# Two-block transformer kernel on 8 cores: the opening by tile, causal masks written first in 32-row tiles, mean-free norms, and a new order on every engine

**Trace summary.** One profiled execution on the slowest core, in us unless ns is written; L12 is line 12 of the kernel. 1 busy time (PEld: TensorE's weight loads), 2 busy tenths in 40 slices (PEclk: granted clock), 3 DMA queues, 4 the chain that ended last, 5 costly groups with the idle time before them and its releaser, 6 DMA issues.

```text
span 74.2 us, 1906 instructions; the slowest of 8 cores (73.5 to 74.2 us)
## 1 busy us (share of the span) xinstructions
PE 66.9 (90%) x674; PEld 50.8 (68%) x674; DVE 52.1 (70%) x169; ACT 42.7 (58%) x125; POOL 31.9 (43%) x55
## 2 busy tenths in 40 slices
PE   4999997589999999999998999999988999999970
PEld 4997585378477735768764765775756689999960
DVE  0192588995899984809889654538899997758470
ACT  3944199996301019697239479975565587339200
POOL 5878300000999899988000330021021734435230
PEclk9999999999999999999999999999999999999999
DMA  0979750038040620000000000000000000000201
GB/s 7 253 97 330 258 67 13 0 123 301 18 141 0 215 72 4 9 0 9 9 0 0 4 0 9 0 0 0 0 0 0 0 0 9 0 4 0 70 25 46
DMA packets 3481, 3.89 MB, mean 52 GB/s; under 512 B 464, under 2 KB 2832, under 8 KB 3472
## 3 DMA queue, kind: packets, MB, share of 16 engines
q1 hardware_dynamic: 3328, 3.64, 17.3%
q10 hardware_dynamic: 144, 0.13, 0.5%
HBM read 1.90 MB, written 0.26 MB: 29 GB/s over the span
## 4 chain that ended last, share of the span: by engine, by line
PE 44%; DVE 34%; ACT 11%; issue 5%; POOLq 1%; POOL 1%; DVEq 0%
DVE a_nmax L681 16%; PE bank_d L833 6%; ACT probs L521 5%; PE bank_a L826 3%; PE bank_a L981 3%; ACT q_exp L491 3%; DVE m_nmax L728 2%; ACT m_exp L548 2%; PE bank_c L1062 2%; PE bank_d L1062 1%; DVE q_nmax L628 1%; PE bank_d L1044 1%; PE bank_b L981 1%; PE bank_c L930 1%; PE bank_d L930 1%
## 5 line engine op out<-in xcount | busy, mean ns | idle before, releaser
L435 POOL TENSOR_TENSOR p_rstd<-p_mv,power 128x1 f32<-128x1 f32 x4 | 2.4, 608 | 14.5 <-DVE p_mv L720 14.5
L425 POOL TENSOR_SCALAR W_neg<-W_sb,W_nthr 128x512 f32<-128x512 f32 x2 | 4.0, 2011 | 10.4 <-DVE W_nthr L606 10.4
L681 DVE TENSOR_REDUCE a_nmax<-bank_c 128x2 f32<-128x512 f32 (+1 forms) x7 | 4.8, 683 | 1.3 <-PE bank_c L935 1.2
L833 PE MATMUL bank_d<-ones 128*128 128x128 f32 x20 | 4.6, 429 | 1.0 <-DVE ones L594 1.0
L833 PEld LDWEIGHTS bank_d<-ones 128*128 128x128 f32 x20 | 4.3, 331 | 1.0 <-DVE ones L594 1.0
L445 POOL TENSOR_TENSOR z_rstd<-z_mv,power 128x1 f32<-128x1 f32 x4 | 2.2, 548 | 6.1 <-DVE z_mv L773 6.1
L681 DVE TENSOR_REDUCE a_nmax<-bank_b 128x2 f32<-128x512 f32 (+1 forms) x7 | 4.6, 678 | 0.0
L843 PE MATMUL bank_a<-ones 128*128 128x128 f32 x24 | 3.6, 279 | 1.0 <-DVE kq_parts L660 1.0
L521 ACT ACTIVATE probs<-bank_d 128x512 f32<-128x512 f32 x7 | 4.0, 594 | 0.6 <-PE bank_c L954 0.6
L521 ACT ACTIVATE probs<-bank_a 128x512 f32<-128x512 f32 x6 | 3.6, 597 | 1.1 <-PE bank_a L963 1.1
L981 PE MATMUL bank_a<-probs,v_head 128*32 128x128 f32 x128 | 4.1, 275 | 0.1
(11 more groups left out here) (260 smaller groups left out, 230.6 us busy)
## 6 DMA issues: line engine op xcount, KB each, us to landing
strips<-kq_parts SPq DMA_DIRECT2D x6, 256.0 KB, 2.6
W_sb<-in_W SPq DMA_DIRECT2D x1, 512.0 KB, 6.7
pfV_sb<-in_pfV SPq DMA_DIRECT2D x1, 320.0 KB, 7.2
pfKT_sb<-in_pfKT SPq DMA_DIRECT2D x1, 256.0 KB, 6.2
out<-x_out SPq DMA_DIRECT2D x4, 64.0 KB, 1.6
KT_sb<-in_KT SPq DMA_DIRECT2D x1, 192.0 KB, 3.2
V_sb<-in_V SPq DMA_DIRECT2D x1, 192.0 KB, 5.3
x_in<-in_x SPq DMA_DIRECT2D x1, 128.0 KB, 2.6
```

Source lines behind the costliest of these rows:

```text
L425: nc.gpsimd.tensor_scalar(W_neg[:, i, :], W_sb[:, i, :], W_nthr[:, i:i + 1], 1.0, ALU.is_lt, ALU.mult)\
L435: nc.gpsimd.tensor_tensor(s.p_rstd[:, t:t + 1], s.p_mv[:, t, 1:2], power[:, 0:1], ALU.pow)\
L681: nc.vector.tensor_reduce(s.a_nmax[:, t, g, js[0]:js[-1] + 1], bank_of(s, f"row{u}", g)[:].rearrange("p (a b) -> p a b", a=len(js)), axis= ...
L833: mm(A.d[:, 0:P], ones[:], ones[:], start=True, stop=True)
```

**Starting point.**

| | before |
|---|---|
| time, median of 3 (lowest to highest) | 75.98 us (75.89 to 75.99) |
| span of the profiled execution | 74.2 us, cores 73.5 to 74.2 us |
| PE / PE weight load busy | 66.9 us (90%) / 50.8 us (68%) |
| DVE busy | 52.1 us (70%) |
| ACT busy | 42.7 us (58%) |
| POOL busy | 31.9 us (43%) |
| chain that ended last | PE 44%, DVE 34%, ACT 11%, issue 5% |
| granted TensorE clock | 1.00 in every slice |

**Computes.**

```python
# x: (16, 256, 128); EMB = 128; 16 heads of 8; N = 128; fK, fV: (512, 128)
def pattention(x, K, V):
    a = softmax(EMB ** -0.5 * einsum('btc,nc->btn', x, K), axis=-1)
    return einsum('btn,nc->btc', a, V)

def attn(x, qK, qV, kK, kV, vK, vV, pK, pV, fK, fV):
    x_in = x
    h = layer_norm(x)
    q, k, v = pattention(h, qK, qV), pattention(h, kK, kV), pattention(h, vK, vV)
    o = causal_sdpa(to_heads(q), to_heads(k), to_heads(v))     # 16 heads, mask = tril
    x = pattention(merge(o), pK, pV) + x_in
    return pattention(layer_norm(x), fK, fV) + x

def ffn(x, W1, b1, W2, b2):                                    # W quantised to -1, 0, 1
    h = relu(x @ quantize(W1).T + b1)
    return h @ quantize(W2).T + b2

x = x + layernorm(attn(layernorm(x), ...))
out = x + layernorm(ffn(layernorm(x), ...))
```

**Patch.** Opening: each tile has its own steps, B's tile 0 first; k and q of a tile share a bank; the transposed h is copied out by VectorE instead of ScalarE; the stacks are 12 DMAs of a tile each instead of 6, one of them issued by ScalarE. Masks: built for 32 partitions and spread by three DMAs, written into the bank by 16 matmuls of 32 rows ahead of the scores. Norms: pV and fV lose their row means once, so y1 and y2 have no mean; the variance is one multiply-and-sum, and x2 is kept without its mean (GpSimd adds it again). Fillers are 8 at the start and 30 later (10 and 24 before). The orders of all engines and the bank uses are new. The diff, cut to its core:

```diff
+    EPS_Q = EPS * EPS / (1.0 + EPS)
+    SCALE_Q = SCALE * (1.0 + EPS) ** -0.5
 # sync: stacks by tile
-    def stack(s, slot, parts):
-        sp.dma_start(s.strips[slot::SLOTS].bitcast(F32), s.kq_parts[:, parts, :].bitcast(F32))
+    def spread_masks():
+        sp.wait_ge(*pool_prep.at("col_mask"))
+        for g in range(1, G):
+            sp.dma_start(masks[STRIP * g:STRIP * (g + 1)], masks[0:STRIP]).then_inc(masks_spread, 16)
+    def stack_low(s, t, i):
+        sp.wait_ge(*s.dve_low.at(f"low{t}"))
+        parts = (slice(1, 3), slice(0, 4, 3))[i]
+        sp.dma_start(s.strips[1 + i::SLOTS, :, :, t * P:(t + 1) * P].bitcast(F32),
+                     s.kq_parts[:, parts, t * P:(t + 1) * P].bitcast(F32)).then_inc(s.stacked[t], 16)
 # gpsimd
+    def centre_V(i):
+        pool.wait_ge(*pool_means.at("nmean"))
+        for s in (A, B):
+            pool.wait_ge(*s.dve_prob.at("q1"))
+        a, n = ((0, 1), (1, KC))[i]
+        nc.gpsimd.tensor_tensor(pfV_sb[:, a:a + n, :], pfV_sb[:, a:a + n, :],
+                                pfV_nmean[:, a:a + n].unsqueeze(2).broadcast_to([P, n, C]), ALU.add)
+    def keep_x2(s, t):
+        pool.wait_ge(*s.dve_tail[t].at("x2"))
+        nc.gpsimd.tensor_scalar(s.x2[:, t, :], s.x2_ln[:, t, :], s.q_mv[:, t, 0:1], 1.0, ALU.add, ALU.mult)
 # vector
+    def v_means():
+        dve.wait_ge(pf_loaded, 32)
+        nc.vector.tensor_reduce(pfV_sum[:], pfV_sb[:], axis=AX.X, op=ALU.add)
+    def qkv_lnT(s, t):
+        dve.wait_ge(*s.pe_h.at(f"T{t}"))
+        nc.vector.tensor_scalar(s.hT[:, tile(t)], tile_bank(s, t, "h_T")[:, 0:P], SCALE_Q, None, ALU.mult)
+    def square_mean(square, rows, mean):
+        return nc.vector.tensor_tensor_reduce(square, rows, rows, 1.0 / C, EPS, ALU.mult, ALU.add, mean)
     def proj_y(s, t): ...
-        nc.vector.bn_stats(s.tail_stats[:, 0, t, 0:6], s.y1[:, t, :])
-        nc.vector.bn_aggr(s.p_mv[:, t, :], s.tail_stats[:, 0, t, :])
-    def proj_ln(s, t):
-        centre(s.f_ln[:, t, :], s.y1[:, t, :], s.p_mv, t)
+    def proj_var(s, t):
+        square_mean(s.y1_sq[:, t, :], s.y1[:, t, :], s.p_var[:, t:t + 1])
     def mix_y(s, t): ...
-        bn_stats, bn_aggr; mix_centre: centre(s.y2_ln[:, t, :], s.y2[:, t, :], s.m_mv, t)
+    def mix_var(s, t):
+        square_mean(s.y2_sq[:, t, :], s.y2[:, t, :], s.m_var[:, t:t + 1])
     def mix_ln(s, t):
-        scale_add(s.x2[:, t, :], s.y2_ln[:, t, :], s.m_rstd, t, s.x_in[:, t, :]); bn_stats; bn_aggr
+        scale_add(s.x2_ln[:, t, :], s.y2[:, t, :], s.m_rstd, t, s.h_ln[:, t, :])
+    def z_var(s, t):
+        square_mean(s.x2_sq[:, t, :], s.x2_ln[:, t, :], s.z_var[:, t:t + 1])
 # tensor
+    def causal(heads, which):
+        for i in range(G):
+            for g in range(G):
+                at = slice(STRIP * g, STRIP * (g + 1))
+                unit = ident_bf[at, at].unsqueeze(1).broadcast_to([STRIP, heads[g].shape[1], STRIP])
+                mm(heads[g][:, :, STRIP * i:STRIP * (i + 1)], masks[at, which, i, :], unit,
+                   start=i == 0, stop=False, skip_group_check=True)
+    def row_masks(s, u):
+        t, js = ROW_QUADS[u]
+        pe.wait_ge(*dve_prep.at("ident_bf"))
+        pe.wait_ge(masks_spread, 16 * (G - 1))
+        for g in range(G):
+            await_bank(s, f"row{u}", g)
+        causal([bank_of(s, f"row{u}", g)[:].rearrange("p (a b) -> p a b", a=len(js))[:, :, t * P:(t + 1) * P]
+                for g in range(G)], 0)
     def row(s, u):
-        pe.wait_ge(s.stacked, 16 * STACKS)
+        for earlier in range(t + 1):
+            pe.wait_ge(s.stacked[earlier], 16 * STACKS)
         for n, j in enumerate(js):
             for g in range(G): ...
-        pe.wait_ge(*pool_prep.at("row_mask"))
-        for g in range(G):
-            mm(heads[:, :, t * P:keys], ident_bf[:], row_mask[:, 0:len(js), :], start=False, stop=True)
     def col(s, u): ...                       # the same: col_masks(s, u) ahead of the scores
-        for g in range(G):
-            mm(bank_of(s, f"col{u}", g)[:], ident_bf[:], col_mask[:].rearrange("p a b -> p (a b)"), ...)
 # orders, TensorE's
-    (row, A, 0), (row, A, 1), (max_T, A, 0), (row, A, 2), (v, B), (col, A, 0), (max_T, A, 1), (row, B, 0), ...
-    (up, A, 1, 1), (up, B, 0, 0), (down, A, 1), (z_T, B, 1), (up, B, 0, 1), (up, B, 1, 0), (up, B, 1, 1),
-    (down, B, 0), (down, B, 1)
+    (kq, A, 0), (kq_T, A, 1), (row_masks, B, 0), (v, A), ..., (row, B, 0), (kq_T, B, 1), (v, B), ...,
+    (row_masks, A, 0), (row, A, 0), ..., (max_T, B, 0), ..., (row_masks, A, 1), (row, A, 1), ...
+    (z_T, A, 1), (down, B, 0), (up, A, 1, 0), (down, A, 0), (up, A, 1, 1), (z_T, B, 1), (down, A, 1),
+    (up, B, 1, 0), (up, B, 1, 1), (down, B, 1)
```

More of the change, by code:

```diff
@@ L86, in build_block @@
         ones = sb("ones", [P, P])
[L87 to L88 removed]
+        masks = sb("masks", [P, 2, G, P], BF16)
         power = sb("power", [P, 4])
[L90 removed]
         KT_sb = sb("KT_sb", [C, 3 * NP])
@@ L221, in sequence, with by_tile @@
-            s.act_q = track("act_q", ["exp0", "exp1", "prob_T", "high"])
-            s.act_v = track("act_v", ["exp0", "exp1"])
+            def by_tile(step):
+                return [f"{step}{t}" for t in range(NT)]
+            quads = [f"{u}_{g}" for u in range(3) for g in range(G)]
+            s.pe_h = track("pe_h", by_tile("T"))
+            s.pe_qkv = track("pe_qkv", by_tile("logits"))
+            s.pe_kq_T = track("pe_kq_T", by_tile("T"))
+            s.pe_kq = track("pe_kq", by_tile("out"))
@@ L223, in sequence @@
+            s.dve_v = track("dve_v", ["rsum", "prob_T", "v0", "v1"])
+            s.dve_h = track("dve_h", by_tile("T"))
+            s.act_exp = [track(f"act_exp{t}_", ["q", "k", "v"]) for t in range(NT)]
+            s.act_kq_T = track("act_kq_T", by_tile("T"))
+            s.act_high = track("act_high", by_tile("high"))
+            s.pool_ln = track("pool_ln", ["rstd"])
+            s.pool_x2 = [track(f"pool_x2_{t}_", ["x2"]) for t in range(NT)]
             s.pool_x1 = track("pool_x1", ["var", "rstd", "x1_0", "x1_1"])
-            s.pool_ln = track("pool_ln", ["var", "rstd"])
@@ L225, in sequence @@
-            quads = [f"{u}_{g}" for u in range(3) for g in range(G)]
+            s.act_v = track("act_v", ["zero", "one"])
             s.pe_row = track("pe_row", [f"row{at}" for at in quads])
-            s.pe_max = track("pe_max", ["max_T0", "max_T1"])
+            s.pe_max = track("pe_max", by_tile("max_T"))
             s.dve_row = track("dve_row", [f"max{at}" for at in quads])
-            s.act_max = track("act_max", ["max_T0", "max_T1"])
+            s.act_max = track("act_max", by_tile("max_T"))
@@ L250, in build_block @@
         STACKS = 3
-        BANKS = (A.a, A.b, A.c, A.d, B.a, B.b, B.c, B.d)
+        BANKS = [bank(f"bank_{i}") for i in range(8)]
         USES = [
[L253 to L273, removed]
@@ L275, in build_block @@
+                    (B, "down:1", (6,)),]
         BANK_OF = {(owner, name): at for owner, name, at in USES}
@@ L279, in bank_of, with tile_bank @@
             return BANKS[BANK_OF[s, step][g]]
-        def tail_bank(s, t, step):
+        def tile_bank(s, t, step):
             return bank_of(s, f"{step}:{t}")
@@ L291, in user_before, with last_reader @@
                     return owner, name, banks.index(at)
-            return (A, B)[at // 4], "abcd"[at % 4], 0
-        WARM = 10
+            return None, "", 0
+        def last_reader(s, name, g):
+            if name.startswith("row"):
+                return s.dve_row.at(f"max{name[3:]}_{g}")
+            if name.startswith("col"):
+                return s.act_col.at(f"exp{name[3:]}_{g}")
+            if name == "sums":
+                return dve_thr.at("thr")
+            if name == "v_T":
+                return s.dve_v.at("prob_T")
+            if name == "v":
+                return s.dve_v.at("v1")
+            step, t = name.split(":")
+            tail = {"act": s.act_tail, "dve": s.dve_tail}
+            t = int(t)
+            return {"h_T": lambda: s.dve_h.at(f"T{t}"),
+                    "qkv": lambda: s.act_exp[t].at("v"),
+                    "kq_T": lambda: s.act_kq_T.at(f"T{t}"),
+                    "kq": lambda: s.dve_low.at(f"low{t}"),
+                    "max_T": lambda: s.act_max.at(f"max_T{t}"),
+                    "pv": lambda: s.act_pv.at(f"out{t}"),
+                    "att_T": lambda: s.dve_tail[t].at("o"),
+                    "o_T": lambda: s.act_tail[t].at("o_T"),
+                    "logits": lambda: s.act_tail[t].at("exp"),
+                    "prob_T": lambda: s.dve_tail[t].at("prob_T"),
+                    "out": lambda: s.dve_tail[t].at("y"),
+                    "ln_T": lambda: s.act_tail[t].at("lnT"),
+                    "mix_logits": lambda: s.act_tail[t].at("mix_exp"),
+                    "mix_prob_T0": lambda: s.act_tail[t].at("mix_prob_T0"),
+                    "mix_prob_T1": lambda: s.act_tail[t].at("mix_prob_T1"),
+                    "mix_out": lambda: s.dve_tail[t].at("mix_y"),
```

(129 more changed lines are left out.)

673 lines of the change are left out of this document (342 added, 331 removed).

**Outcome.** The kernel now needs 5.9% less time.

The change makes the kernel faster: 71.5 us against 75.96 us before (71.46 and 71.51 us; ratio 0.9413, 95% interval 0.9395 to 0.9432), 4.5 us less. Two more of its four runs took 72.84 and 73.07 us, because core 2 fell to a mean clock of 0.976 in them, and the ratio leaves them out.

What follows compares the result with a forecast made beforehand. Bounds: the opening until 19.86 us, then VectorE's row maxima, then a chain of VectorE norms and TensorE products. Gains 2.5 + 1.5 + 1.5 = 5.5 us, less about 1.5 us, gave 72.0 us, range 69.2 to 74.8 us.

Steps and rivals of the forecast that it cites:

- The opening: Start of the kernel: B's tile 0 first brings the first row maximum near 17 us, 2.5 to 3 us earlier; 2.5 counted.
- The masks: Ahead of the scores: sixteen small matmuls take about a third of four wide ones' time; perhaps 1.5 us on the path.
- The norms: VectorE, four tiles, two each: 0.70 us of passes become 0.35 us, about 3 us in all, perhaps 1.5 on the path.
- The sum: Whole kernel: gains of 5.5 us less about 1.5 us given back, so 76.0 us becomes 72.0 us.
- what is given back: About 1.5 us lost to fuller queues, B's last tile's up and down alone at the end, and GpSimd's added work.
- strongest opposite case: Opening: late masks or 12 small stacks stall TensorE and VectorE 4 us or more; about 76.8 us; chance of slower 0.12.

**Why the time was predicted right, and the norms and the clock were not.**

The main cause. The kernel gains 4.5 us (71.5 against 75.96 us) because its critical stretch, from the opening through the row maxima, starts 2.9 us earlier (first maximum at 17.0 instead of 19.9 us) and runs 2.2 us shorter (17.2 instead of 19.4 us). The tail gives 0.6 us back. The shorter stretch is the work of the small masks: put the old masks back and it takes 19.6 us again. The earlier start belongs to the new opening and order, and it stays at 2.5 us with old norms and masks. The gain reaches the end only because two other parts keep pace with it: the light norms in the tail, and fillers that hold TensorE's clock.

- **The opening.** The prediction put the first maximum near 17 us, 2.5 to 3 us earlier, since one tile's exponentials, transposes and splits are enough. It starts at 17.0 us, so the size was right. Its reasons held only in part. The prediction had both tiles and six stacks of the split parts through before the first scores; it was the three stacks of sequence A, and TensorE's weight loads waited 0.33 us for them. Right ahead of the split of k at 14.56 us VectorE cleared the strips with two fills of 0.91 us, and the changed kernel does that at 1.1 and 2.3 us; up to about 0.8 us of the 2.9 us may be this move, an estimate from those rows that no run separates. That a shift of the opening reaches the end is shown: with 14 more products of ones at the start, which took 3.9 us, the first maximum came 4.9 us later on core 0, and the spans of cores 0 and 6, at full clock, grew by 4.7 and 4.3 us. With old norms and masks in the new order the maxima still ran 2.5 us ahead of the kernel before, at the first and at the last.
- **The masks.** The prediction gave them 1.5 us of the path. Put back alone in the changed kernel they cost 4.0 us (75.5 us), 2.9 us of it by the last maximum. The mechanism was right and the size too small: the new order has them on TensorE's path, with 0.54 and 0.81 us for sets that take 0.23 to 0.45 us in small tiles. The Trainium skill, "TensorEngine Tiling (Array Packing)", section "Key Properties", says that tiles of the array can load weights and multiply in parallel; the trace agrees, with 16 column-mask matmuls of 128 columns in 0.41 us, where three of the four old ones, of 512 columns each, took 0.81 us.
- **The norms.** The prediction counted 0.70 us of passes against 0.35 us for one, eight times, and put half of the 3 us on the path, as 1.5 us that adds to the rest. The pass took 0.29 us and 0.08 us for its readout, as estimated; there are twelve of them and not eight, as the norm of x2 takes one too. But the term doesn't exist by itself: in the kernel before, the light norms alone gave 76.01 us, ratio 1.0008, although they took some 2.5 us of norm steps off its chain. The path went on through exponentials and products instead. In the new order the old norms cost 6.1 us (77.6 us), 4.9 us on a core that kept its clock. The failed step is the one that took a share of VectorE's saved time as path time in any order. What a norm costs is set by the order around it: with the old norms in the new order TensorE waited for a chain of statistics, aggregation and centring, busy 2.20 of 4 us from 52 us on the slowest core, against 3.81 us in the changed kernel.
- **The clock.** The prediction didn't weigh it at all, since the granted clock was 1.00 in every slice before. It is the largest term that a run took out. Without 18 of the fillers, products of ones in the stretch of the maxima, the changed kernel took 80.5 us, 9.0 us more: TensorE was busy 1.85 of 4 us from 20 us, and its granted clock then lay at 0.50, the level of 1.2 GHz, until after 48 us. The light masks alone in the old order, which make TensorE's work less, took 78.6 us in the median and 77.5 us at best, slower than the kernel they were meant to relieve. With light norms too it was 81.0 us, but there the value sums, one VectorE step put ahead of the low part of k, cost the clock in the opening as well. That light masks need fillers or other work in their place is the reading of these runs; a run of the old order with light masks and more fillers wasn't made.
- **The sum.** The prediction gave back 1.5 us; the tail and the end gave back 0.6 us. The forecast of 72.0 us came close to 71.5 us partly by luck, as its terms don't add: the masks were put too low, the norms had no gain of their own, and what is given back was put too high. With light norms and small masks both taken out, opening, order and fillers alone took 80.1 us, 4.2 us slower than before, so the parts pay only together. The strongest opposite case, late masks and stacks that stop TensorE and VectorE in the opening, didn't happen here: VectorE waited 0.44 us for the second set of row scores. With 14 more products of ones at the start TensorE did wait for the stacks, 1.4 us on core 0 and 2.0 us on core 1, and core 1 lost its clock.

What stays open: no run has the new order with the old opening, or the old order with the new opening, so how the 2.9 us divide between steps by tile, the earlier clearing of the strips and the order is not shown.

**What to carry to other kernels.**

A part of a change has no price of its own when every engine follows a fixed order: measure it both ways, alone in the old kernel and taken out of the new one. Before TensorE's work is cut in a stretch where it waits for another engine, look at its busy time in windows, and fill the wait with other work or with products of ones. Here a granted clock that fell to half cost more than the work saved. A step on the chain isn't worth its length: look for what the path would take instead.

**What the runs showed of the hardware that was not expected.**

- A single short hole can cost the clock. With TensorE busy 0.33 of 2 us from 14 us, the granted clock was 0.85 in the next 2 us and 0.50 in the 2 us after; that was the kernel before with value sums put on VectorE ahead of the low part of k, and moving that one step (0.8 us of VectorE) brought it from 1.0187 to 1.0008 of the time before. It isn't certain: in that launch four of the eight cores lost the clock, and core 1, busy 0.65 of the same 2 us, kept it. The Trainium skill, "TensorE: Matmul & The Clock Gate", section "What's actually happening", says that activity releases a throttle whose default is half the clock; the traces agree, with 0.50 and 1.00 as the levels.
- Once down, it can stay down long. Without the 18 fillers it lay at 0.50 on the slowest core in every window from 24 to 48 us. TensorE was busy 2.78, 3.55 and 3.31 of 4 us in the first three, and all the time in the next three. Core 6 had the same start and was back at 1.00 from 40 us, after one such full window. The Trainium skill, "TensorE: Matmul & The Clock Gate", section "HAM oscillation — how this bites in real kernels", advises, for thin matmul loops with DMA waits, to restructure the loop so that TensorE stays warm or to give it larger matmuls. Keeping its clock up pays here too, with fillers as the means: 71.5 us with them and 80.5 us without.
- The cores of one launch part ways. With 14 more products of ones at the start, cores with the same instructions spanned 73.4 to 77.0 us at clocks of 1.000 to 0.956, so a fall that isn't certain still sets the time, as the slowest core counts.
